# Building the count tiles of a two-layer graph network as pairs (i, i+25) instead of (2i, 2i+1)

## What was changed

A new helper gives the count tile of a pair and a half: `pair + h * 25`. Pair i now holds tiles i and i+25. Every access by tile number goes through it: the write to `counts`, its loads in the second and third convolution, the row of `node` that a dense product is added to, and `sub_start`. `sub_table` stays indexed by the running number of a sub, so its entries are written in the new order: the last instruction of `shifted` becomes two, one for each half. Waits still count subs and tiles in the order in which they are built.

```diff
+        def tile_of(pair, h):
+            return pair + h * PAIRS
...
-                    sp.dma_start(counts[bass.ds(i * 2 + h, 1), :, :].rearrange("a p n -> p (a n)"),
+                    sp.dma_start(counts[bass.ds(tile_of(i, h), 1), :, :].rearrange("a p n -> p (a n)"),
...
-                                         counts[bass.ds(i * 2 + h, 1), :, :].rearrange("a p n -> p (a n)")
+                                         counts[bass.ds(tile_of(i, h), 1), :, :].rearrange("a p n -> p (a n)")
...
-                mine = node[:, bass.ds(i * 2 + h, 1), :].rearrange("p a f -> p (a f)")
+                mine = node[:, bass.ds(tile_of(i, h), 1), :].rearrange("p a f -> p (a f)")
...
-                then(nc.vector.tensor_single_scalar(to, sets_of(sub_i), 7, ALU.logical_shift_right))
+                by_pair = to.rearrange("a (i h s) k -> a i h s k", h=2, s=TURNS // SETS)
+                for h in range(2):
+                    half = sets_of(sub_i)[:, h * (SUBS // SETS // 2):(h + 1) * (SUBS // SETS // 2), :]
+                    then(nc.vector.tensor_single_scalar(by_pair[:, :, h, :, :],
+                                                        half.rearrange("a (i s) k -> a i s k", s=TURNS // SETS),
+                                                        7, ALU.logical_shift_right))
...
-            def subs(s4):
+            def subs(s4, nodes4):
                 for a in range(SETS):
-                    sub = s4 * SETS + a
+                    sub = nodes4 * SETS + a
...
-                            subs(i * (2 * P // SUB // SETS) + (j * 2 + q))
+                            subs(i * (2 * TURNS // SETS) + (j * 2 + q),
+                                 tile_of(i, h) * (TURNS // SETS) + (j % 2 * 2 + q))
```

## What the kernel has to compute

```python
def _gcn_conv(x, W, b, src, dst, norm):
    h = x @ W
    msg = h[src] * norm[:, None]
    return jax.ops.segment_sum(msg, dst, num_segments=N) + b

h = jnp.maximum(_layernorm(x, axis=-1), 0.0)
x = x + _L0_gnn_ref(h, edge_index, W1, b1, W2, b2, W3, b3)          # three _gcn_conv, relu between
h = jnp.maximum(_layernorm(x, axis=-1), 0.0)
x = x + silu(segment_sum((h @ W_pre.T + b_pre)[src] * (edge_attr @ W_rad.T + b_rad), dst) @ W_post.T + b_post)
```

## Where the time went without the edit

| | |
|---|---|
| median of three runs | 5896.86 us (5894.55 to 5936.55) |
| profiled execution | 5911.64 us, span 5909.8 us |
| granted TensorE clock, mean | 0.819 |
| PE busy | 4498.9 us (76%) |
| VectorE (DVE) busy | 2831.0 us (48%) |
| GpSimd (POOL) busy | 2942.4 us (50%) |
| ScalarE (ACT) busy | 946.4 us (16%) |

### One profiled run, no edit

How to read it: one execution, slowest core, us unless ns; L and a number is a source line. 1 busy time by engine, 2 the same in 40 slices (tenths; PEclk the granted TensorE clock), 3 DMA queues, 4 the chain that set the end, 5 groups by cost and what they waited for, 6 DMA issues and landing times.

```text
span 5909.8 us, 111101 instructions
## 1 busy us (share of the span) xinstructions
PE 4498.9 (76%) x31388; PEld 3593.4 (61%) x31389; DVE 2831.0 (48%) x8076; ACT 946.4 (16%) x2182; POOL 2942.4 (50%) x3031
## 2 busy tenths in 40 slices
PE   6957777888888888999689996666666666666665
PEld 4743344555555558999689995655555555555554
DVE  6778777777777765222252222532222222222225
ACT  0001233344445552000010000100000000000002
POOL 0002233455510002777637775077777777777772
PEclk9998999999999996999869997566666666666665
DMA  1000011122211112555225553022222222222221
GB/s 34 0 9 20 30 44 57 59 63 71 73 61 67 67 67 73 178 178 177 66 87 178 179 177 78 22 46 47 46 47 47 47 46 47 47 46 47 47 47 32
DMA packets 158668, 407.12 MB, mean 69 GB/s; under 512 B 67564, under 2 KB 80940, under 8 KB 139124
## 3 DMA queue, kind: packets, MB, share of 16 engines
q1 hardware_dynamic: 62068, 305.32, 14.7%
q0 software_dynamic: 96256, 98.76, 8.7%
HBM read 307.53 MB, written 96.33 MB: 68 GB/s over the span
## 4 chain that ended last, share of the span: by engine, by line
PE 40%; POOL 26%; issue 18%; DVE 10%; DVEq 4%; DMA 1%; SPq 0%; ACT 0%; POOLq 0%; ACTq 0%
POOL rows_flat L511 26%; PE ps L1275 14%; PE ps L1255 6%; PE ps L1376 5%; PE ps L1350 5%; PE ps L1389 5%; PE ps L1247 4%; DVE sumT L980 4%; DVE stage_fn L695 1%; PE ps L1233 1%; DVEq L1055 1%; DVEq L695 1%; DVE hot L1213 1%; DVEq L980 1%; DVE hot L689 0%
## 5 line engine op out<-in xcount | busy, mean ns | idle before, releaser
L511 POOL DMA_INDIRECT rows_flat<-table,row_stage x3008 | 2897.1, 963 | 1710.8 <-issue 1600.0
L1255 PE MATMUL ps<-hot,msg_flat 128*64 128x160 f32 x3136 | 811.5, 446 | 717.1 <-DVE msg_flat L801 717.1
L1255 PEld LDWEIGHTS ps<-hot,msg_flat 128*64 128x64 f32 x3136 | 652.5, 216 | 832.3 <-issue 731.7
L1376 PE MATMUL ps<-sumT,stage_fn 128*128 128x392 f16 x3976 | 858.9, 336 | 333.3 <-DVE sumT L980 193.2
L980 DVE TENSOR_SCALAR sumT<-stage_fn,sub_start,sumT 128x784 f16<-128x784 f16 x1988 | 893.9, 484 | 4.6 <-issue 3.5
L1376 PEld LDWEIGHTS ps<-sumT,stage_fn 128*128 128x128 f16 x3976 | 311.6, 98 | 859.7 <-issue 561.2
L1275 PE MATMUL ps<-wide,ring 128*128 128x192 bf16 x9800 | 826.4, 246 | 0.0
L591 ACT ACTIVATE ring<-ps 128x784 fp8e4<-128x784 f32 x800 | 657.2, 822 | 1002.6 <-PE ps L1376 968.2
L1275 PEld LDWEIGHTS ps<-wide,ring 128*128 128x128 fp8e4 x9800 | 803.8, 98 | 22.7 <-issue 22.7
L689 DVE TENSOR_SCALAR hot<-iota,dst_rel 128x160 f32<-128x160 f32 x3008 | 702.4, 305 | 227.1 <-issue 183.5
L801 DVE TENSOR_TENSOR msg_flat<-rows_flat,ps 128x512 f32<-128x512 f32 x196 | 134.7, 687 | 1009.0 <-DMA rows_flat<-table,row_stage 1003.9
(11 more groups left out here) (146 smaller groups left out, 2060.8 us busy)
## 6 DMA issues: line engine op xcount, KB each, us to landing
ring<-counts SPq DMA_DIRECT2D x100, 1568.0 KB
counts<-ring SPq DMA_DIRECT2D x50, 1568.0 KB, 6.3
rows_flat<-table,row_stage POOLq DMA_INDIRECT x3008
ring<-in_radial SPq DMA_DIRECT2D x196, 200.0 KB
table<-node SPq DMA_DIRECT2D x56, 224.0 KB, 1.9
out<-node SPq DMA_DIRECT2D x13, 224.0 KB
ring<-in_dst SPq DMA_DIRECT2D x1, 784.0 KB
ring<-in_src SPq DMA_DIRECT2D x1, 784.0 KB
```

Of the source, the lines that this page charges most:

```text
L511: nc.gpsimd.indirect_dma_start(out=rows[:, j, k * D:(k + 1) * D], out_offset=None, in_=table[:, :], in_offset=bass.IndirectOffsetOnAxis(ap ...
L1255: s = nc.tensor.matmul(to, of, mats[:, k, :], start=(k == 0), stop=(k == BLOCK_TILES - 1))
L1376: m = nc.tensor.matmul(to[:, c, :], sources[:, :, k], joint[k][:, c * (JOINT // 2):(c + 1) * (JOINT // 2)], start=first, stop=True, skip_g ...
```

## Timing with the edit

New time over old: 0.9942, so faster.

The changed kernel takes 5889.53 us in the median of 20 runs, the kernel before 5924.91 us in 20 runs beside them. The ratio is 0.9942, with a 95% interval of 0.9925 to 0.9958, so it is 25 to 44 us faster.

A forecast was written before the change was run, and what follows sets the result against it. DVE was taken to bound the first pairs of the build loop and PE the later ones, each leaving the other idle. Seven terms summed to -31.6 us, from 5896.86 to 5865.3 us; range 5828 to 5900.

The forecast's parts named there:

- term 7: Writing of the sub table: two instructions more, +0.3 us.
- term 1: Loop tops: DVE's wait falls from 8.68 to 4.74 us after pairs 0 to 4, from 7.04 after pair 5; -22.0 us.
- 2 and 3: Mid-pair hand-over to thin tiles, pairs 0 to 8, -17.1 us; pair 0's third slot, without a dense product in front, -3.2.
- term 5: Second wait before DVE's third sub, 1.3 us exposed in six pairs, in tiles 3 to 8; +8 us.
- Term 4: Tiles 15 to 24: 18 extras move to pairs without edge blocks, costing about 0.33 us instead of some 0.53; -3.6 us.
- terms 5 and 6: Second wait exposed in six pairs, +8 us; extras of tiles 1 to 14 in two slots instead of four, +6 us.
- The first rival: Loop tops: the longer wait isn't the write, but goes with dense code or costs the same anywhere; -9.6 us, chance 0.15.
- The rival of slack that crosses: Build loop: thin slots give their 3.3 us to dense ones; 5772 us, or 5838 if a third crosses; chance 0.14.
- The slower rival: Subs of tiles 0 to 8: DVE's register work grows, +5 us in sum or 5939 us in all; chance 0.08.

The follow-up runs named there:

- r4: Changed kernel with each pair's tiles swapped, thin tile (i+25) first and dense tile (i) second; loop 1721.65 us, whole kernel 0.9969 of before.
- r2: Kernel before, order of tiles kept, with the write of a pair's second tile issued two evictions later; whole kernel 0.9903 of before, loop 1682.4 us.
- the late write: SP issues the write of a pair's second tile two evictions later; loop 1682.4 us on the kernel before, 1667.2 us on the changed one.
- r8: Changed kernel's code with the helper giving 2i + h and the table to match, so the order of before; loop 1702.98 us.
- r12: Changed kernel with four idle semaphore increments in DVE's loop, one behind each slot; loop 9.5 us shorter, whole kernel 0.9927 of before.
- r3: Changed kernel with the write of a pair's second tile issued two evictions later; loop 1667.17 us, whole kernel 0.9869 of before.
- r5: Changed kernel with each pair's thin tile first, dense tile second, and the second tile's write two evictions later; loop 1690.19 us.
- r6: Changed kernel with the writes of both tiles of a pair issued two evictions later; whole kernel 0.9924 of before.
- r11: Kernel before with seven idle semaphore increments spread over DVE's loop body; loop 1718.56 us, whole kernel 0.9996 of before.

## Review

### Why the prediction was right

Forecast was 31.6 us less, 5865 us against a median of 5896.86; measured is a ratio of 0.9942, which is 34 us, and 5889.53 us, inside the range of 5828 to 5900. The median of before in the larger sample was 28 us over the three runs I had, which is why the predicted time is low by 24 us while the gain is near.

That the gain is so near is in part luck. The forecast put all of it into the loop, -31.9 us there with term 7 left out, and the loop gave 22.0 us in the profiles, two thirds of that. The other 12 us aren't located. The interval (25 to 44 us) reaches almost down to the loop's 22, so they may be nothing, but r4, whose loop is no shorter than before's, was 18 us faster too. The mechanisms of terms 1, 2, 3 and 5 are borne out by the rows below. Term 4 missed by 5 us, terms 5 and 6 together by 3, and terms 1 to 3 by 2.

The stages: pair 0 at about 164 us was 165.8. Pairs 1 to 14 near 1024 us were 1026.4. Pairs 15 to 24 near 500 us were 505.0. The terms:

**1, loop tops, -22.0.** They fell from 127.4 to 106.3 us in sum, -21.1. The cause is shown: r2 shortens the same tops by moving the write alone, r4 makes twelve of them long by putting the dense tile last. I had written that no row shows the fetch itself; the DMA packets do, and they wait for the write's (r2). The first rival, that the long top goes with dense code or costs the same anywhere, falls by r2.

**2 and 3, hand-over to a thin tile and the slot without a dense product, -20.3.** Tile 25 in the second half of pair 0 took 29.35 us (I had said 29 or less), tile 27 in pair 2 31.45 us, where such a tile took 33.0:

```profile
628.43:657.78 29.35, 24.43 (x187) 16.30 (x186) 21.95 (x67) 14.62 (x34) 20.32 (x20) 1.00 0.30 95
...
809.15:840.60 31.45, 27.57 (x219) 19.41 (x217) 23.08 (x70) 14.59 (x34) 18.54 (x18) 1.00 0.29 94
```

Summed over the fifteen pairs with edge blocks the thin tiles are 19.2 us under 33.0 each. The pairs reached further than I said (0 to 11 instead of 0 to 8), with less in each: 1.0 to 1.8 us in pairs 1 to 11 instead of 1.9, and 3.65 us in pair 0 instead of 5.1. The hand-over itself is there: DVE starts the thin tile 1.6 to 2.6 us after the dense tile's last eviction began in pairs 0 to 11, and 0.8 us after it or earlier in pairs 12 to 14, where the thin tiles take 33.0 us or more.

**4, extras in pairs without edge blocks, -3.6.** This step failed, though it is small. Pairs 15 to 24 rose by 11.0 us for 18 extras, 0.61 us each, and by 9.4 us (0.52 each) with the late write in both orders. I had priced them by PE's two matmuls, 0.33 us, and they cost what they cost elsewhere, 0.53 us, or a little more. With 0.61 against 0.53 the term is +1.5 instead of -3.6.

**5 and 6, the second wait and the concentration of extras, +14.** They came to about +17, which is what is left of the loop's -22.0 when -21.1, -19.2 and +1.5 are taken off. The second wait is there, and larger than 1.3 us: after pair 4, in tile 5, it is 3.12 us and stands before the extra of the second sub (timeline of DVE):

```profile
999.88 0.86 DVE L989 TENSOR_SCALAR sumT<-stage_fn,sub_start,sumT 128x784 f16<-128x784 f16 x2
1003.86 0.29 DVE L699 TENSOR_TENSOR stage_fn<-stage_fn,src_rem 128x128 f16<-128x128 f16 x1 [3.12 <-issue]
```

I had put it at tiles 3 to 8, and it stands also at tiles 9 to 13, which had none before since the long top covered it or they weren't at a top. Tile 3 has none of over 1 us and tiles 1, 2 and 4 have little. Over all pairs (idle times of over 1 us in the first three subs, the top's left out) it rose from 37 to 45 us, which is the +8 of term 5, but not at the places that I gave. Concentration costs nothing by itself: with the late write tiles 2, 4, 6, 8, 10 and 12 took 53.6, 44.5, 37.5, 35.7, 32.0 and 30.6 us in pairs (i, i+25) and 53.5, 44.0, 37.5, 36.4, 32.0 and 30.3 us in pairs (2i, 2i+1). All of tiles 1 to 14, their tops left out, took 559.5 us in before and 580.0 in after, but 556.5 and 551.5 with the late write. So the excess of after's dense tiles goes with the write, and the right name for terms 5 and 6 together is: the write now comes just ahead of every dense tile.

**7 and the address arithmetic, 0.** r8 was to show that the new code costs nothing. It shows that it isn't neutral: the loop got 16 us shorter by it. So what was measured against before isn't all a matter of order. How much the order brings depends on where the code lies: 22.0 us between the two kernels as they are, 5.9 against r8, 15.4 between r8 and r12, 15.2 between r2 and r3. The direction is the same in each, and so is the mechanism of term 1 (the six long tops, 7.6 to 8.0 us, become 4.4 to 4.6 between r8 and r12). The exact size at equal code was not measured.

**The rival of slack that crosses** got nothing. In r4 and r5 thin tiles hand over to dense ones with no loop top between, and the dense ones took no less (46.5 us for tile 4 against 45.8 in after).

**The slower rival** (more register work on DVE) had its premise right: 140 more sequencer instructions in after's loop and 200 in r8's, six to eight an iteration, where I had expected none. They cost nothing that shows: tile 0, the densest, took 135.5 us in before, 136.4 in after and 134.2 in r8.

### What to carry to other kernels

When work is reordered so that two bounds take turns, look first at what happens at each hand-over: here all of the gain was in waits at hand-overs and loop tops, and none in the idle time of the two engines, which a lead of four subs did not carry over (r4, r5). Whether a deeper buffer would was not tried. A wait that no engine ends, at the top of a loop, should be laid beside the DMAs in flight at that moment, the packets of the instruction queue among them. A large write just ahead of it made it twice as long, and a delay of that write by two evictions brought more (37 us) than the change of order (22 us), with an edit of a few lines. It can be overdone: the same delay for the first tile's write cost 9 us (r6).

### What the runs showed of the hardware

The first instruction of DVE's loop came 3.3 to 3.6 us after the branch when no write was in flight (r2) or it was issued behind the branch (before, after pairs 6 to 14). It came 7.1 to 7.3 us after the branch when a write of 1.57 MB had been issued about 1 us ahead of it (before, after pairs 0 to 4). The idle times in the rows are longer, 4.74 and 8.6 us, since they begin ahead of the branch. This agrees with the Trainium skill, page "Runtime: NRT & Kernel Launch", section on instruction fetch mechanics, in that a taken branch out of the fetched window waits for a DMA. That such a fetch comes after the packets of the kernel's own write is what before and r2 add: its two packets started 4.0 to 4.4 us behind the branch with the write ahead of them, and 0.4 to 0.8 us without.

Four idle instructions in a loop body of DVE made the loop 9.5 us shorter (r12), seven in another version nothing (r11), and new code for the same order of tiles 16 us (r8). A difference of 10 us between two versions of this kernel says little about the idea behind them until the code has been shifted once.
